# Weight quantization in two VectorE passes per chunk, with the convolution ahead and the second sequence's gates moved into the tiles

## What was changed

A chunk's threshold test and size become one VectorE pass: TensorE forms |w| - threshold x scale in a bank of its own (DB), and VectorE multiplies the copied sum (`wsize`) by the test `DB > 0`. The step is a subtraction on GpSimd instead of a TensorE gap and a ScalarE copy; ScalarE copies the joined sum out of PSUM. Sums turn between two banks instead of three. Weight chunks are loaded into twelve places of their own, without waiting. In START the convolution comes ahead of the weights and the gates; the gates of sequence 1 and its dt product and softplus move from the prologue into tiles 0 and 1 (FIRST), with the later convolution channels spread anew; the normalization of sequence 1 moves to the middle and its transposes to the end of the prologue. TensorE enters the first tile after eight chunks; the scaling of `wo` moves from the prologue into tile 0.

```diff
-FIRST = {(0, 1): [("conv", 0)], (1, 0): [("conv", 1)], (1, 2): [("conv", 2)]}
-FIRST.update({at: parts for at, parts in FRONT.items() if at[0] >= 2})
-FIRST_DT = {(0, 0): range(0, 2), (0, 3): range(2, 5), (1, 1): range(5, 7), (1, 3): range(7, 9), (2, 0): range(9, 12)}
+FIRST = {(0, 0): [("dt", 0), ("conv", 0)], (0, 1): [("gate", 0)], (0, 2): [("conv", 1)], (0, 3): [("gate", 1)],
+         (1, 0): [("conv", 2)], (1, 1): [("gate", 2)], (1, 2): [("conv", 3)], (1, 3): [("gate", 3)],
+         (2, 0): [("conv", 4)], (2, 1): [("conv", 5)]}
+FIRST.update({at: parts for at, parts in FRONT.items() if at == (2, 3) or at[0] > 2})
+FIRST_DT = {(0, 3): range(0, 2), (1, 0): range(2, 4), (1, 1): range(4, 7), (1, 3): range(7, 9), (2, 0): range(9, 12)}
 
...
-START = [("turn_x", 0), ("dt", 0), ("gate", 0), ("gate", 1), ("weights", 0), ("gate", 2), ("gate", 3),
-         ("weights", 1), ("conv", 0), ("turn_x", 1), ("weights", 2), ("conv", 1), ("ahead", 0), ("weights", 3),
-         ("conv", 2), ("ahead", 1), ("weights", 4), ("conv", 3), ("ahead", 2), ("weights", 5), ("conv", 4), ("ahead", 3),
-         ("dt", 1), ("weights", 6), ("conv", 5), ("weights", 7), ("back_x", 0), ("back_x", 1), ("weights", 8), ("back_x", 2),
-         ("back_x", 3), ("weights", 9), ("back_b", 0), ("weights", 10), ("decays", 0), ("weights", 11),
-         ("decays", 1)]
-WF_IN = "wf_even_in", "wf_odd_in"
-WEIGHTS_AHEAD = 1
+START = [("turn_x", 0), ("dt", 0), ("conv", 0), ("conv", 1), ("steps", 0), ("weights", 0), ("gate", 0), ("conv", 2),
+         ("weights", 1), ("gate", 1), ("conv", 3), ("steps", 1), ("weights", 2), ("gate", 2), ("conv", 4),
+         ("weights", 3), ("gate", 3), ("conv", 5), ("weights", 4), ("back_x", 0), ("home", 0), ("weights", 5),
+         ("norm", 1), ("back_x", 1), ("back_x", 2), ("back_x", 3), ("back_b", 0), ("weights", 6), ("decays", 0),
+         ("weights", 7), ("xn", 1), ("decays", 1), ("weights", 8), ("turn_x", 1), ("weights", 9), ("weights", 10),
+         ("weights", 11)]
+WEIGHTS_AHEAD = 2
+ABOVE = 0.5 * (1.0 + 2.0 ** -8)
...
+        wspare = expo[:, TPB:2 * TPB].rearrange("p i k h -> p (i k h)")
+
+        def wstage(c):
+            return hh[:, c // 2, 512 * (c % 2):512 * (c % 2 + 1)] if c < 4 else sgate[:, TPB + c - 4, :] if c < 8 else \
+                wspare[:, 512 * (c - 8):512 * (c - 7)]
+
+        def wstage2(r):
+            return hh[:, r, :] if r < 2 else sgate[:, 2 * r:2 * r + 2, :].rearrange("p a c -> p (a c)") if r < 4 else \
+                wspare[:, 1024 * (r - 4):1024 * (r - 3)]
+
         wscale = tf[:].rearrange("p a c -> p (a c)")[:, 0:QR * 256].bitcast(BF16).rearrange("p (b c) -> p b c", c=512)
-        wabs, wbig, wsign = (
+        wabs, wsize, wsign = (
             vt[:, 1].rearrange("p a c -> p (a c)")[:, QR * 256 * n:QR * 256 * (n + 1)].bitcast(BF16)
             .rearrange("p (b c) -> p b c", c=512) for n in range(3))
         wstep = y[:].rearrange("p a c -> p (a c)").bitcast(BF16).rearrange("p (b c) -> p b c", c=512)
-        QB = SCAN + [MB]
+        QB, DB = SCAN, MB
...
+            def weight_pair(r):
+                sp.dma_start(wstage2(r), wf_in[:, 2 * r:2 * r + 2, :].rearrange("p a c -> p (a c)"))\
+                    .then_inc(s[f"wf{r}_in"], 16)
+
+            for r in range(3):
+                weight_pair(r)
             sp.dma_start(cst[:, P:N_CONST], const_in[:, P:N_CONST]).then_inc(s["const_in"], 16)
-            for r in range(2, NQ // 2):
-                j = 2 * r % QR
-                sp.wait_ge(s["q_sign"], 2 * r + 2 - QR)
-                sp.dma_start(wstage[:, j:j + 2, :], wf_in[:, 2 * r:2 * r + 2, :])\
-                    .then_inc(s[WF_IN[r % 2]], 16)
+            for r in range(3, NQ // 2):
+                weight_pair(r)
...
             def ffn_down(t):
                 n = 0
+                if t == 0:
+                    pe.wait_ge(s["q_done"], NQ)
...
             def mamba_down(t):
                 pe.wait_ge(s["hgT_sb"], t + 1)
+                if t == 0:
+                    pe.wait_ge(s["wo_scaled"], DIN // P)
...
             def group_sums(c):
                 pe.wait_ge(s["q_abs"], c + 1)
-                if c >= 3:
-                    pe.wait_ge(s["q_size"], c - 2)
-                mm(QB[c % 3][:], groups[:], wabs[:, c % QR, :], start=True, stop=True).then_inc(s["q_sum"], 1)
-
-            def scale_gap(c):
-                pe.wait_ge(s["q_scale"], c + 1)
-                mm(QB[c % 3][:], plus[:], wscale[:, c % QR, :], start=True, stop=False)
-                mm(QB[c % 3][:], minus[:], wabs[:, c % QR, :], start=False, stop=True).then_inc(s["q_gap"], 1)
-
-            def size_sum(c):
+                if c >= 2:
+                    pe.wait_ge(s["q_size"], c - 1)
+                mm(QB[c % 2][:], groups[:], wabs[:, c % QR, :], start=True, stop=True).then_inc(s["q_sum"], 1)
+
+            def size_and_test(c):
                 pe.wait_ge(s["q_step"], c + 1)
-                mm(QB[c % 3][:], plus[:], wabs[:, c % QR, :], start=True, stop=False)
-                mm(QB[c % 3][:], plus[:], wstep[:, c % QR, :], start=False, stop=True).then_inc(s["q_join"], 1)
-
-            def weights(c):
-                group_sums(c)
-                if c >= 1:
-                    scale_gap(c - 1)
-                if c >= 2:
-                    size_sum(c - 2)
+                mm(QB[c % 2][:], plus[:], wabs[:, c % QR, :], start=True, stop=False)
+                mm(QB[c % 2][:], plus[:], wstep[:, c % QR, :], start=False, stop=True)
+                if c > 0:
+                    pe.wait_ge(s["q_size"], c)
+                mm(DB[:], plus[:], wabs[:, c % QR, :], start=True, stop=False)
+                mm(DB[:], thresh[:], wscale[:, c % QR, :], start=False, stop=True).then_inc(s["q_join"], 1)
 
             pe.wait_ge(s["ident_in"], 16)
             for part, k in START:
                 if part == "turn_x":
                     if k == 1:
-                        pe.wait_ge(s["xlo_sb"], KT)
+                        pe.wait_ge(s["seg_exp"], ROUNDS)
                     front_a(k)
                 elif part == "dt":
-                    if k == 0:
-                        pe.wait_ge(s["wi_in"], 16)
-                    front_dt(k)
-                elif part == "ahead":
-                    if k >= 2:
-                        pe.wait_ge(s["gate_silu"], TPB + k - 1)
-                    elif k == 0:
-                        pe.wait_ge(s["xnT_sb"], 2 * KT)
-                        pe.wait_ge(s["xlo_sb"], 2 * KT)
-                    front_gate(1, k, TB[k % 2])
+                    pe.wait_ge(s["wi_in"], 16)
+                    front_dt(0)
                 elif part == "gate":
                     if k >= 2:
                         pe.wait_ge(s["gate_silu"], k - 1)
-                    front_gate(0, k, bank[k % 2])
+                    else:
+                        pe.wait_ge(s["xlo_sb"], KT)
+                    front_gate(0, k, TB[k % 2])
                 elif part == "weights":
                     if k == 0:
                         pe.wait_ge(s["groups_set"], 3)
                         pe.wait_ge(s["signs_set"], 2)
                         pe.wait_ge(s["dt_raw"], 1)
-                    weights(k)
+                    group_sums(k)
+                    if k >= 1:
+                        size_and_test(k - 1)
                 elif part == "conv":
-                    if k == 0:
-                        pe.wait_ge(s["gate_silu"], TPB)
                     if k >= 2:
                         pe.wait_ge(s["conv_d"], k - 1)
                     channels(0, k, bank[k % 2])
                 elif part == "back_x":
                     if k == 0:
-                        pe.wait_ge(s["gate_silu"], 2 * TPB)
+                        pe.wait_ge(s["gate_silu"], TPB)
                         pe.wait_ge(s["conv_out"], CB)
                     back_x(0, k, True)
-                    if k == 2:
-                        pe.wait_ge(s["conv_out"], NCH)
-                        pe.wait_ge(s["dt_raw"], 2)
-                        prepare(0, 0)
+                elif part == "home":
+                    pe.wait_ge(s["conv_out"], NCH)
+                    prepare(0, 0)
...
-            scale_gap(NQ - 1)
-            size_sum(NQ - 2)
-            size_sum(NQ - 1)
-            pe.wait_ge(s["q_done"], NQ)
-            pe.wait_ge(s["wo_scaled"], DIN // P)
+            size_and_test(NQ - 1)
+            pe.wait_ge(s["q_done"], KT * 2 * HALVES)
             for b in range(BATCH):
...
+            def scale_wo():
+                act.wait_ge(s["wo_in"], 16)
+                for c in range(DIN // P):
+                    run(wo[:, c, :], wo[:, c, :], ACT.Copy, "wo_scaled", scale=normw[:, c:c + 1])
...
+                    if t == 0:
+                        scale_wo()
...
             def weights(c):
                 if c % 2 == 0:
-                    act.wait_ge(s[WF_IN[c // 2 % 2]], c // 4 * 16 + 16)
+                    act.wait_ge(s[f"wf{c // 2}_in"], 16)
                 if c >= QR:
```

(144 more changed lines are left out.)

7 lines of the change are left out of this document (1 added, 6 removed).

## What the kernel has to compute

```python
def _L0_attn_ref(hidden_states, ...):
        ...
        b, l, _ = hidden_states.shape
        proj = hidden_states @ in_proj_w.T
        gate = proj[..., :D_IN]
        xBC = proj[..., D_IN:D_IN + CONV_DIM]
        dt = proj[..., D_IN + CONV_DIM:]
        xp = jnp.pad(xBC, ((0, 0), (K - 1, 0), (0, 0)))
        conv = conv_b + sum((conv_w[:, i] * xp[:, i:i + l, :] for i in range(K)))
        xBC = jax.nn.silu(conv)
        ...
        dt = jax.nn.softplus(dt + dt_bias)
        A = -jnp.exp(A_log)
        y = _ssd(x * dt[..., None], dt * A, Bm, Cm)
        y = y + D[None, None, :, None] * x
        y = y.reshape(b, l, D_IN)
        hg = y * jax.nn.silu(gate)
        var = jnp.mean(hg * hg, axis=-1, keepdims=True)
        y = hg * jax.lax.rsqrt(var + EPS) * norm_w
        return y @ out_proj_w.T

def ternary_quant(w_fp32, g=GROUP_SIZE):          # g = 64
        w = w_fp32.astype(jnp.bfloat16)
        w_g = w.reshape(-1, g)
        scale = jnp.clip(jnp.mean(jnp.abs(w_g), axis=-1, keepdims=True), 1e-08, None)
        q = jnp.clip(jnp.round(w_g / scale), -1, 1)
        w_hat = (q * scale).reshape(w.shape)
        return w + jax.lax.stop_gradient(w_hat - w)

def _L0_ffn_ref(x, w_gate_up, w_proj):
        wq_gu = ternary_quant(w_gate_up)          # 2048 x 256
        gu = jnp.einsum('bsd,hd->bsh', x, wq_gu)
        gate, up = jnp.split(gu, 2, axis=-1)
        h = jax.nn.silu(gate) * up
        hn = rms_norm(h)
        wq_p = ternary_quant(w_proj)              # 256 x 1024
        return jnp.einsum('bsh,dh->bsd', hn, wq_p)

x = L0_attn_hidden_states                         # 4 x 512 x 256 float32
xn = _layernorm(x, axis=-1)
s = _L0_attn_ref(xn, ...)
g = _silu(_L0_ffn_ref(xn, ...))
return x + s * g
```

## Where the time went without the edit

| what | value |
|---|---|
| median of 3 runs | 435.56 us (435.52 to 436.01) |
| profiled execution, its own time | 436.52 us |
| profiled execution, span of the core | 434.7 us |
| busy PE / DVE / ACT / POOL | 367.4 / 306.8 / 224.6 / 152.7 us |
| idle of PE before the matmul of L481, behind DVE L1106 | 13.7 us |
| value pass of a chunk on POOL, L973 | x12, 1223 ns each |
| one ACT_TABLE_LOAD between 20 and 75 us | 1283 ns mean |
| first matmul of the tiles (L461) | starts at 76.52 us |

### Its profile

The page is one execution under the profiler, slowest core; times in us unless marked ns, Lnnn a source line. Parts: engine busy times, 40 slices in busy tenths (PEclk is TensorE's granted clock), DMA queues, the critical chain, the costliest instruction groups (busy, mean ns, idle before and its releaser), DMA issues.

```text
span 434.7 us, 5013 instructions
## 1 busy us (share of the span) xinstructions
PE 367.4 (85%) x1538; PEld 211.9 (49%) x1556; DVE 306.8 (71%) x544; ACT 224.6 (52%) x415; POOL 152.7 (35%) x157
## 2 busy tenths in 40 slices
PE   1989967774969898998989898988989899999984
PEld 1634544231544556544444556545544566555553
DVE  3889885797587883759696774668896737667641
ACT  1677679150343858463434858363534666443442
POOL 1002234533034150607052340607071516357342
PEclk9999989896999999999999999999999999999999
DMA  7612164232313132322313041423222143442400
GB/s 233 199 49 66 52 217 131 84 105 81 101 40 112 44 121 74 103 93 95 98 52 126 29 126 57 122 74 109 86 92 101 44 120 104 132 126 103 135 29 26
DMA packets 22411, 42.27 MB, mean 97 GB/s; under 512 B 4208, under 2 KB 8944, under 8 KB 22256
## 3 DMA queue, kind: packets, MB, share of 16 engines
q1 hardware_dynamic: 22384, 41.94, 30.0%
HBM read 34.59 MB, written 7.34 MB: 96 GB/s over the span
## 4 chain that ended last, share of the span: by engine, by line
PE 42%; DVE 27%; ACT 9%; issue 8%; DMA 7%; SPq 6%; POOL 1%; POOLq 0%; DVEq 0%; ACTq 0%
PE bank L481 10%; PE bank L412 9%; SPq L365 6%; PE bank L461 5%; DVE ca L1061 4%; PE bank L446 4%; DMA vt<-scr 4%; DVE vt L1101 3%; DVE bank L1106 3%; PE bank L406 2%; PE bank L508 2%; PE bank L399 2%; ACT ca L710 2%; DMA scr<-home 2%; DVE vt L1095 2%
## 5 line engine op out<-in xcount | busy, mean ns | idle before, releaser
L481 PE MATMUL bank<-vt 128*128 128x512 f32 x160 | 83.2, 618 | 22.2 <-DVE bank L1106 13.7
L1061 DVE SCALAR_TENSOR_TENSOR ca<-bank,convw,ca 128x511 f32<-128x511 f32 (+2 forms) x72 | 53.9, 748 | 21.8 <-ACT ca L710 19.9
L710 ACT ACTIVATE tf<-bank 128x512 f32<-128x512 f32 x32 | 19.1, 598 | 79.2 <-PE bank L461 79.2
L1106 DVE TENSOR_TENSOR bank<-bank,expo 128x512 f32<-128x512 f32 x60 | 41.6, 694 | 25.7 <-PE bank L481 25.7
L927 POOL TENSOR_TENSOR vt<-vt,expo 128x512 f32<-128x512 f32 x48 | 52.1, 1108 | 4.2 <-DMA vt<-scr 4.2
L481 PEld LDWEIGHTS bank<-vt 128*128 128x128 f32 x160 | 28.2, 192 | 45.6 <-issue 30.0
L944 POOL TENSOR_TENSOR xall<-xall,fout 128x256 f32<-128x256 f32 x16 | 16.5, 1031 | 90.1 <-DVE fout L1136 90.1
L461 PE MATMUL bank<-wq,xhi 128*128 128x512 bf16 x113 | 36.7, 397 | 12.3 <-issue 7.0
L412 PE MATMUL bank<-xnT,wi 128*128 128x512 f32 x96 | 45.1, 592 | 0.0
L916 POOL TENSOR_TENSOR hr<-hv,mhalf 128x1 f32<-128x1 f32 x16 | 8.6, 538 | 103.9 <-ACT hv L710 103.9
L461 PE MATMUL bank<-wq,xlo 128*128 128x512 bf16 x128 | 39.7, 393 | 0.0
(11 more groups left out here) (108 smaller groups left out, 715.1 us busy)
## 6 DMA issues: line engine op xcount, KB each, us to landing
scr<-home SPq DMA_DIRECT2D x16, 320.0 KB, 2.2
vt<-scr SPq DMA_DIRECT2D x16, 250.0 KB
vt<-scr SPq DMA_DIRECT2D x16, 220.0 KB
vt<-scr SPq DMA_DIRECT2D x32, 100.0 KB
vt<-scr SPq DMA_DIRECT2D x16, 200.0 KB
hh<-in_wf SPq DMA_DIRECT2D x6, 512.0 KB, 3.8
vt<-scr SPq DMA_DIRECT2D x16, 187.5 KB
vt<-scr SPq DMA_DIRECT2D x32, 75.0 KB
```

The lines of the kernel that those rows point to most:

```text
L481: last = mm(SCAN[i % 2][:], vt[:, i % 2, k, DIN:VCOLS], vt[:, i % 2, k, 0:DIN], start=i == 0 and k == 0, stop=k != 3, skip_group_check=True)
L710: nc.scalar.activation(out_ap, in_ap, func, **kw).then_inc(s[name], 1)
L1061: stt(ca[:, c % 2, sh:SEQ], src[:, 0:SEQ - sh], convw[:, c, tap:tap + 1], ca[:, c % 2, sh:SEQ], ALU.mult, ALU.add).then_inc(s[name], 1)
L1106: v.tensor_tensor(acc, acc, decay((b % 2) * TPB + i, E_SCALE + k), ALU.mult).then_inc(s["scaled"], 1)
```

## Measured

The kernel now needs 3.6% more time.

The changed kernel takes 451.57 us (median of 4 runs, 449.69 to 452.08) where the kernel before takes 435.54 us (4 runs, 434.96 to 436.01): a ratio of 1.0357, with a 95% interval of 1.0337 to 1.0378. It is 16 us slower; 438.0 had been predicted.

What follows compares the result with a forecast made beforehand. The prediction took the kernel ahead of the first tile to be held in turn by VectorE and a loop of short hops. It summed 435.6 + 2.5 + 1 - 1 = 438 us, range 432.0 to 443.0.

Steps and rivals of the forecast that it cites:

- the prologue's term: Ahead of the first tile: the last size pass ends near 77 us, 2.5 us later than before.
- A VectorE pass per chunk, 8.3 us, comes off: Weight chunks ahead of the first tile: one of three VectorE passes is removed, 12 x 0.69 = 8.3 us.
- The strongest way to the other side: Chunks follow without a stall behind the exponents, half of 8.3 us comes off, end at 431; faster had chance 0.28.
- The first scale pass comes near 29 us instead of 25.03: Start of the chunks: convolution waits behind two chunks of ScalarE work, VectorE idles about 3.5 us, first scaling near 29.
- The stalls come between the last seven chunks, and the last size pass ends near 77 us: Backward transposes, exponents, a 1.28 us table load and second sequence's transposes come between these chunks; end 2.5 us later.
- The estimate of 2.7 us a chunk at best: Each chunk's path with two banks: VectorE 0.68, GpSimd about 1.2, TensorE about 1.0, ScalarE 0.6, VectorE 0.68 us.
- The clock gives back 1 us: Tiles 0 and 1: moved TensorE work fills gaps and may lift the granted clock, so 1 us is taken back.
- The second sequence's normalization moved late costs time: Prologue: VectorE idles about 3.5 us from 17.3 us on, where before it runs the normalization.
- The gates and the dt product fill gaps in the tiles, 1 us for the rest: Tiles 0 and 1: most of the 8.6 us moved there fills TensorE's gaps; 1 us counted for what doesn't fit.

## Review

### Why the prediction was wrong

The direction was right, the size was not: 2.4 us were forecast and 16.0 measured. The step that failed is the prologue's term: the end of the last size pass was put near 77 us, 2.5 us later than before, and came at 87.3, 12.8 us later. **The main cause is the new order of the prologue's list on engines that run strictly in order. It puts convolution channels behind a chunk's join and a gate on TensorE, and the join behind VectorE's late first scale pass, so that TensorE and VectorE wait for each other in turn; behind TensorE's longer gaps its granted clock is halved, and the work there is slow.** With the old way of a chunk kept and only the order changed, the kernel took 447.88 us against 435.45; with the old order kept and only the chunk changed, 435.93. With TensorE's gaps filled by matmuls of no use, the changed kernel took 443.53 us instead of 451.57.

Step by step:

- *A VectorE pass per chunk, 8.3 us, comes off.* True of the busy time, worth nothing in the end. With the new chunk alone VectorE's waits grew by as much, ahead of the joined pass from 3.7 to 9.1 us and ahead of the convolution's taps from 2.8 to 6.0, and the time was unchanged (ratio 1.0006). The strongest way to the other side, half of these 8.3 us coming off and an end at 431, fell with it; it also lay outside the stated range, whose lower end was 432.
- *The first scale pass comes near 29 us instead of 25.03.* Right: 28.67 us. But the prediction looked only at what VectorE does until then. It didn't ask what TensorE does: nothing, for 5.55 us, and then it works at a granted clock of 0.50.
- *The stalls come between the last seven chunks, and the last size pass ends near 77 us.* This is the step that failed. From 29 to 77 us it gave the chunks 48 us, less than the 49.5 of before; they took 58.7. Before, the seventh scale pass starts at 50.79 us, after at 62.27: 11.5 of the 12.8 us are lost by then, and the stretch from there to the end of the last size pass, where the prediction had its stalls, grows only from 23.7 to 25.0 us. Beyond the 3.6 us of the late start, 7.8 us were lost in the first six chunks, with two waits of VectorE of 4.47 and 4.28 us for a convolution channel. No term of the sum was TensorE's queue there: at full clock join and test about 1 us, gate 1.7, channel 1.7, then ScalarE's tap 0.8, all in a row between a scale pass and VectorE's taps. Channels ahead of gates, nothing else, brought the waits to 2.90 and 0.88 us and the time from 451.57 to 446.06.
- *The estimate of 2.7 us a chunk at best* doesn't follow from the terms beside it, which add up to 4.2 us, but was about right for full clock. In the changed kernel the last two scale passes start at 77.91 and 81.84 us, 3.9 us apart, with the join's matmuls at 0.63 us; with the gaps filled and the clock at 1.00 they start at 73.04 and 76.12, 3.1 apart. From the sixth chunk's scale pass to the end of the last size pass, the filled kernel needs 54.14 to 80.5 us, 26.4; the changed one 57.90 to 87.3, 29.4.
- *The clock gives back 1 us.* The sign was wrong. The clock was thought of only in the tiles, where it rose a little (over tiles 0 to 3 to 0.97 from 0.95, in tile 0 itself 0.94 after 0.97). In the prologue it fell: the slices of 10 us from 30 to 60 have 0.73, 0.83 and 0.83, before 1.00, 1.00 and 0.95. Filling the gaps was worth 8.0 us, half of the loss. The Trainium skill says on its page TensorE: Matmul & The Clock Gate (What's actually happening) that "the default state is throttled, and activity releases the throttle"; the trace agrees, with 1.00 before the gap of 5.55 us, 0.50 behind it, and 1.00 up to 80 us once the gaps are filled.
- *The second sequence's normalization moved late costs time.* Right, and a side cause: with it back at the start the kernel took 448.16 us, 3.4 us less.
- *The gates and the dt product fill gaps in the tiles, 1 us for the rest.* Too small. Moved alone, they make the kernel 438.00 us against 435.12, a ratio of 1.0051 (1.0013 to 1.0089); tile 0 gets 5.4 us longer, and by the end of tile 3 3.5 us of that are left (3.0 in the changed kernel). The prologue didn't get shorter at all, as it ended at the same time without 8.6 us of TensorE's work.

The gains of the separate cures (8.0, 5.5 and 3.4 us) overlap and can't be added: a convolution channel that comes earlier also shortens an idle time and so a stretch at half clock. With the gaps filled the kernel is still 8.0 us above before: 5.6 us of it have arisen by the time tile 0 computes the home rows of the next tile (85.26 us, before 79.63), with a granted clock of 1.00 up to 80 us, and the rest is about what the moved gates cost alone. It wasn't taken apart further. The new chunk inside the new order seems to cost 0.5% more than the old chunk there, but the two intervals overlap, and why was not tested.

### What to carry to other kernels

When a list of work is reordered for engines that run in order, write down for each engine what it stands behind, not only for the one that seems to bind; a term that no engine's busy time shows (join, gate, channel, tap in a row) made much of this loss. An idle TensorE can cost twice: the gap, here 5.55 us, and the work behind it at half clock, here a gate of 3.47 us instead of 1.88. So ask of every new wait on TensorE what follows it. And a pass taken off a busy engine gains only if the engine has something else to do than wait: here 8.3 us of VectorE's work became as much waiting for the other engines.

### What the runs showed of the hardware

A kernel can get 8.0 us faster by 15 matmuls whose result nobody reads (451.57 to 443.53 us), if they about fit into the gaps; with a filling that overruns the gaps the same kernel took 459.34 us, with a granted clock of 1.00 up to 90 us.

The column of the granted clock doesn't show everything. It has 1.00 from 10 to 12 us of the changed kernel, yet the same eight transposes that take 1.04 us later take 1.94 there, and the kernel before starts just so:

```profile
9.92 1.94 PE L404 MATMUL bank<-cst,xn 128*128 128x128 f32 x8 [9.92 <-DVE xn L1030]
...
71.33 1.04 PE L404 MATMUL bank<-cst,xn 128*128 128x128 f32 x8
```

A GpSimd pass beside it can make a VectorE pass longer. In the changed kernel the four passes of the second sequence's normalization take 2.21 us while GpSimd's value pass (L979) runs beside them; one of the four takes 1.24 us, the others 0.41. The pass that computes home rows, which reads two operands from SBUF, takes 1.55 us in tile 0 beside GpSimd's L930 and 0.68 in tile 1, where GpSimd is idle:

```profile
67.92 2.21 DVE L1030 TENSOR_SCALAR xn<-xall,meanvar,rstd 128x256 f32<-128x256 f32 x4
68.08 1.25 POOL L979 TENSOR_TENSOR wq<-vt 128x512 bf16<-128x512 bf16 x1 [1.28 <-DVE vt L1217]
...
88.89 4.21 POOL L930 TENSOR_TENSOR vt<-vt,expo 128x512 f32<-128x512 f32 x3
...
92.09 1.55 DVE L1086 TENSOR_TENSOR home<-xnat,dt_all 128x512 f32<-128x512 f32 x1
...
118.78 0.68 DVE L1086 TENSOR_TENSOR home<-xnat,dt_all 128x512 f32<-128x512 f32 x1
```

For the first sequence, with GpSimd idle, the four normalization passes take 1.38 us. The Trainium skill says on its page SBUF — State Buffer (SBUF: two separate sides) that the port pair which the two engines share is "an **exclusive lock**, not a bandwidth split", held for a whole instruction, for VectorE's part by operations in a two-port mode or with two SBUF inputs. The trace is in keeping with that, one pass held and three not, but no run here tests it by itself. VectorE's passes over the weight chunks, which read a PSUM bank, stayed at 0.68 to 0.69 us with or without GpSimd beside them, so this is a small term of the loss.
